# Attention block with routed experts: score visits in pairs, masks first, and another order of the blocks on three queues

**Trace summary.** The page is one execution under the profiler, slowest core; times in us unless marked ns, Lnnn a source line. Parts: engine busy times, 40 slices in busy tenths (PEclk is TensorE's granted clock), DMA queues, the critical chain, the costliest instruction groups (busy, mean ns, idle before and its releaser), DMA issues.

```text
span 2195.8 us, 46876 instructions
## 1 busy us (share of the span) xinstructions
PE 2117.7 (96%) x16008; PEld 1683.6 (77%) x16008; DVE 1657.7 (75%) x3785; ACT 1532.2 (70%) x4693; POOL 1337.9 (61%) x1957
## 2 busy tenths in 40 slices
PE   5989999999999999999999999999999999999897
PEld 4767788777777777877787787787778778777685
DVE  6887777777777777777777778777777777777665
ACT  4766777777677677767767777776777767677574
POOL 5656655576564765557656566656755575665654
PEclk8999999999999999999999999999999999999999
DMA  5112111122211221102221032110222112211135
GB/s 188 54 39 75 45 54 59 32 71 77 74 44 33 95 63 64 59 28 85 67 75 44 28 99 64 63 56 26 89 66 75 44 62 65 69 58 47 61 99 159
DMA packets 84251, 145.71 MB, mean 66 GB/s; under 512 B 9776, under 2 KB 62896, under 8 KB 83888
## 3 DMA queue, kind: packets, MB, share of 16 engines
q1 hardware_dynamic: 77872, 125.93, 17.8%
q0 software_dynamic: 6144, 16.79, 2.5%
HBM read 102.05 MB, written 40.63 MB: 65 GB/s over the span
## 4 chain that ended last, share of the span: by engine, by line
PE 85%; DVE 7%; ACT 3%; issue 2%; POOL 2%; DMA 0%; POOLq 0%; DVEq 0%
PE ps_g L679 34%; PE ps_g L777 13%; PE ps_s L754 13%; PE ps_g L768 12%; PE ps_g L741 5%; PE ps_s L757 4%; PE ps_g L785 3%; PE ps_g L706 1%; ACT prob L574 1%; DVE qk_sin L961 1%; DVE neg_max L975 1%; DVE acc L937 1%; ACT prob_t L582 1%; POOL x_dram L507 1%; DVE ss L964 1%
## 5 line engine op out<-in xcount | busy, mean ns | idle before, releaser
L488 POOL TENSOR_TENSOR qk_rot<-qk_cos,qk_sin 128x128 f32<-128x128 f32 x1024 | 474.4, 486 | 705.1 <-DVE qk_sin L961 692.7
L679 PE MATMUL ps_g<-w_qkv,xn_t 128*128 128x384 f32 (+1 forms) x3072 | 612.3, 348 | 7.9 <-DVE k_t L969 5.2
L574 ACT ACTIVATE prob<-ps_s,neg_max 128x256 f32<-128x256 f32 (+3 forms) x1024 | 535.5, 537 | 112.8 <-DVE neg_max L975 112.7
L679 PEld LDWEIGHTS ps_g<-w_qkv,xn_t 128*128 128x128 f32 x3072 | 528.5, 190 | 21.4 <-DVE k_t L969 13.3
L975 DVE TENSOR_REDUCE neg_max<-ps_s 128x2 f32<-128x512 f32 (+3 forms) x512 | 417.6, 819 | 100.2 <-PE ps_s L757 92.6
L560 ACT ACTIVATE qk_sq<-ps_g 128x256 f32<-128x256 f32 x512 | 197.2, 385 | 359.6 <-PE ps_g L679 357.1
L582 ACT ACTIVATE prob_t<-ps_g 128x512 f32<-128x512 f32 (+2 forms) x768 | 378.7, 532 | 81.5 <-PE ps_g L768 74.8
L494 POOL TENSOR_TENSOR rms_inv<-ss,neg_half 128x8 f32<-128x8 f32 x256 | 423.0, 1652 | 0.0
L768 PE MATMUL ps_g<-ident,prob 128*128 128x128 f32 x2560 | 374.7, 276 | 4.5 <-ACT prob L574 2.7
L754 PE MATMUL ps_s<-k_t,q_t 64*128 64x256 f32 (+3 forms) x3072 | 373.8, 348 | 0.0
L499 POOL TENSOR_TENSOR qk_rot<-qk_rot,rms_inv 128x256 f32<-128x256 f32 x512 | 306.9, 621 | 20.1
(11 more groups left out here) (98 smaller groups left out, 2338.0 us busy)
## 6 DMA issues: line engine op xcount, KB each, us to landing
w_tile<-w_dram SPq DMA_DIRECT2D x120, 512.0 KB, 3.6
x_rows_s<-x_dram SPq DMA_DIRECT2D x120, 128.0 KB, 2.1
y_dram<-y_rows_s SPq DMA_DIRECT2D x120, 128.0 KB, 1.7
xin<-in_x SPq DMA_DIRECT2D x16, 512.0 KB, 4.7
out<-acc SPq DMA_DIRECT2D x15, 512.0 KB, 2.9
w_dram<-w_tile SPq DMA_DIRECT2D x8, 512.0 KB, 2.9
x_dram<-xn SPq DMA_DIRECT2D x2, 1920.0 KB, 15.9
y_back<-in_expert_t SPq DMA_DIRECT2D x8, 256.0 KB, 4.4
```

The lines of the kernel that those rows point to most:

```text
L488: r = pool.tensor_tensor(rot[:, :, a, :], cos[:, :, a, :], sin[:, :, 1 - a, :], ALU.add)
L574: r = act.activation(prob[:, n % 2, h, 0:w], ps_s[n % 2][:, h, 0:w], ACT.Exp, bias=neg_max[:, i, h:h + 1], scale=1.0, accum_out=row_sum[:, ...
L679: r = pe.matmul(ps, lhs(a, c), rhs(b, c), start=(c == parts[0] and (a, b) == TERMS[0]), stop=(c == parts[-1] and (a, b) == TERMS[-1]))
```

**Starting point.**

| | us |
|---|---|
| median of 3 runs | 2210.46 (2209.58 to 2212.76) |
| profiled execution: time, span | 2197.97, 2195.8 |
| PE busy | 2117.7 (96%) |
| PEld (weight loads) busy | 1683.6 (77%) |
| DVE busy | 1657.7 (75%) |
| ACT busy | 1532.2 (70%) |
| POOL busy | 1337.9 (61%) |
| chain that ended last | PE 85%, DVE 7%, ACT 3%, issue 2%, POOL 2% |
| mean granted clock of TensorE | 0.993 |

**Task.**

```python
xn = layernorm(x)
q, k, v = split(xn @ wqkv.T)                  # 16 heads of 64
q, k = rope(rmsnorm(q, q_norm_w)), rope(rmsnorm(k, k_norm_w))
attn = softmax(where(causal, (q @ k.T) * 64**-0.5, -inf))
out = (attn @ v) @ wo.T
chosen = argmax(xn @ gate_w.T)                # one of 8 experts a row
x = x + out + xn + expert_w[chosen] @ xn
```

**Patch.** On TensorE the four score visits of a unit become two calls of two visits each: the four bf16 mask products of both visits come first (start=True), then the twelve score products. The first call stands at the head of the unit, the second behind the transposes of the first two probability tiles. The call waits until the exponentials of all earlier visits are done. The projection moves ahead of the expert tiles, the QKV of the unit after next moves ahead of the last probability transposes. On VectorE the inversion of the sums moves from the end of a unit to the head of the next, the row maxima are taken two by two, and other blocks are moved. On ScalarE the softmaxes run two by two. The order of the PSUM banks in uses() follows. The diff, cut to its core:

```diff
             def scores(u, k0):
+                n0 = NT * u + k0
+                if k0 == 0:
                     pe.wait_ge(s_qk_lo, 2 * (u + 1))
-                if n >= 2:
-                    pe.wait_ge(s_prob, 2 * (n - 1))
-                for m, (a, b) in enumerate(TERMS):
+                if n0 >= 2:
+                    pe.wait_ge(s_prob, 2 * n0)
+                for n in (n0, n0 + 1):
+                    i = ITEMS[n - NT * u]
                     for h in range(HEADS_OF_PAIR):
-                        rows = slice(h * D, (h + 1) * D)
-                        pe.matmul(ps_s[n % 2][:, h, 0:w], q_t[rows, a, tile(i)], k_t[rows, b, 0:w],
-                                  start=(m == 0), stop=(m == 2))
-                for h in range(HEADS_OF_PAIR):
-                    r = pe.matmul(ps_s[n % 2][:, h, tile(i)], ident_b[:, :], mask_b[:, :], start=False, stop=True,
+                        pe.matmul(ps_s[n % 2][:, h, tile(i)], ident_b[:, :], mask_b[:, :], start=True, stop=False,
                                   skip_group_check=True)
-                r.then_inc(s_scores, 1)
+                for n in (n0, n0 + 1):
+                    i, w = ITEMS[n - NT * u], width(n - NT * u)
+                    for m, (a, b) in enumerate(TERMS):
+                        for h in range(HEADS_OF_PAIR):
+                            rows = slice(h * D, (h + 1) * D)
+                            r = pe.matmul(ps_s[n % 2][:, h, 0:w], q_t[rows, a, tile(i)], k_t[rows, b, 0:w],
+                                          start=False, stop=(m == 2), skip_group_check=True)
+                    r.then_inc(s_scores, 1)
...
             def unit(u):     # TensorE
                 tiles = sorted_tiles(u)
+                if live(u):
+                    scores(u, 0)
                 if live(u + 1):
                     qkv(u + 1, 3)
-                if live(u):
-                    scores(u, 1)
+                for i in tiles[0:2]:
+                    transpose_xs(u, i)
                 if live(u - 1):
                     transpose_inverse(u - 1)
                     values(u - 1)
                 if live(u):
                     transpose_probs(u, 0)
+                    transpose_probs(u, 1)
                     scores(u, 2)
-                for i in tiles[0:2]:
-                    transpose_xs(u, i)
-                if live(u):
-                    transpose_probs(u, 1)
                 if turns_x(u):
                     transpose_xn(batch_of(u) + 1)
-                if live(u):
-                    scores(u, 3)
+                if projection(u):
+                    project(u)
                 for i in tiles[0:1]:
                     expert(u, i)
...
-                if projection(u):
-                    project(u)
                 if live(u):
                     transpose_probs(u, 2)
                 if live(u + 1):
                     transpose_qk(u + 1)
                 for i in tiles[1:3]:
                     expert(u, i)
+                if live(u + 2):
+                    qkv(u + 2, 0)
+                    qkv(u + 2, 1)
+                    qkv(u + 2, 2)
...
                 if live(u):
                     transpose_probs(u, 3)
-                if live(u + 2):
-                    qkv(u + 2, 0)
-                    qkv(u + 2, 1)
-                    qkv(u + 2, 2)
-                if live(u + 1):
-                    scores(u + 1, 0)
...
             def unit(u):     # ScalarE
...
                 if live(u + 1):
                     take_qkv(u + 1, 3)
+                for i in tiles[0:2]:
+                    take_xs(u, i)
                 if live(u):
                     softmax(u, 0)
+                    softmax(u, 1)
                 if live(u - 1):
                     take_inverse(u - 1)
                 if live(u):
-                    softmax(u, 1)
                     take_pt(u, 0)
-                for i in tiles[0:2]:
-                    take_xs(u, i)
+                    take_pt(u, 1)
                 if live(u - 1):
                     take_o(u - 1)
+                if turns_x(u):
+                    take_xt(batch_of(u) + 1)
                 if live(u):
                     softmax(u, 2)
-                    take_pt(u, 1)
-                if turns_x(u):
-                    take_xt(batch_of(u) + 1)
+                    softmax(u, 3)
...
                 if live(u):
-                    softmax(u, 3)
                     take_pt(u, 2)
...
                     take_qkv(u + 2, 1)
+                    take_qkv(u + 2, 2)
                 if live(u):
                     take_pt(u, 3)
-                if live(u + 2):
-                    take_qkv(u + 2, 2)
...
             def unit(u):     # VectorE
                 tiles = sorted_tiles(u)
+                if live(u - 1):
+                    invert_sums(u - 1)
                 if live(u):
+                    row_max(u, 0)
                     row_max(u, 1)
...
                 if live(u - 1):
                     normalise_o(u - 1)
                 if live(u):
                     row_max(u, 2)
...
                     row_max(u, 3)
...
+                if projection(u):
+                    take_projection(u)
+                if live(u - 1):
+                    take_o(u - 1)
...
-                if live(u):
-                    invert_sums(u)
-                if live(u + 1):
-                    row_max(u + 1, 0)
```

More of the change, by code:

```diff
@@ L298, in uses @@
                 found += ["qkv3"]
+            found += [f"xs{i}" for i in tiles[0:2]]
             if live(u - 1):
@@ L301, in uses @@
             if live(u):
-                found += ["pt0.0"]
-            found += [f"xs{i}" for i in tiles[0:2]]
-            if live(u):
-                found += ["pt1.0", "pt1.1"]
+                found += ["pt0.0", "pt1.0", "pt1.1"]
             if turns_x(u):
                 found += ["xt0", "xt1"]
-            found += [f"ex{i}" for i in tiles[0:1]] + [f"xs{i}" for i in tiles[2:3]]
             if projection(u):
                 found += ["proj"]
+            found += [f"ex{i}" for i in tiles[0:1]] + [f"xs{i}" for i in tiles[2:3]]
             if live(u):
@@ L315, in uses @@
             found += [f"ex{i}" for i in tiles[1:3]]
+            if live(u + 2):
+                found += ["qkv0", "qkv1", "qkv2"]
             if ranks_in(u) is not None:
@@ L319, in uses @@
                 found += ["pt3.0"]
-            if live(u + 2):
-                found += ["qkv0", "qkv1", "qkv2"]
             return tuple(found)
@@ L742, in transpose_qk, with scores @@
                     r.then_inc(s_qk_t, 1)
-            def scores(u, k):
-                i, w, n = ITEMS[k], width(k), NT * u + k
-                if k == 0:
+            def scores(u, k0):
+                n0 = NT * u + k0
+                if k0 == 0:
                     pe.wait_ge(s_qk_lo, 2 * (u + 1))
-                if n >= 2:
-                    pe.wait_ge(s_prob, 2 * (n - 1))
-                for m, (a, b) in enumerate(TERMS):
+                if n0 >= 2:
+                    pe.wait_ge(s_prob, 2 * n0)
+                for n in (n0, n0 + 1):
+                    i = ITEMS[n - NT * u]
                     for h in range(HEADS_OF_PAIR):
-                        rows = slice(h * D, (h + 1) * D)
-                        pe.matmul(ps_s[n % 2][:, h, 0:w], q_t[rows, a, tile(i)], k_t[rows, b, 0:w],
-                                  start=(m == 0), stop=(m == 2))
-                for h in range(HEADS_OF_PAIR):
-                    r = pe.matmul(ps_s[n % 2][:, h, tile(i)], ident_b[:, :], mask_b[:, :], start=False, stop=True,
-                                  skip_group_check=True)
-                r.then_inc(s_scores, 1)
+                        pe.matmul(ps_s[n % 2][:, h, tile(i)], ident_b[:, :], mask_b[:, :], start=True, stop=False,
+                                  skip_group_check=True)
+                for n in (n0, n0 + 1):
[6 more added lines that the diff above has]
+                    r.then_inc(s_scores, 1)
             def transpose_probs(u, k):
@@ L1005, in unit @@
                 tiles = sorted_tiles(u)
+                if live(u - 1):
+                    invert_sums(u - 1)
                 if live(u):
+                    row_max(u, 0)
                     row_max(u, 1)
+                if live(u + 1):
+                    rope_products(u + 1, 3)
+                for i in tiles[0:2]:
+                    take_xs(u, i)
+                if slots_in(u) is not None:
+                    find_slots(slots_in(u))
                 if live(u) and pair_of(u) == START_PAIR:
                     start_rows(batch_of(u))
-                if live(u + 1):
-                    rope_products(u + 1, 3)
                 if live(u + 1) and pair_of(u) == CHOOSE_PAIR:
                     choose(batch_of(u) + 1)
+                if live(u) and batch_of(u) + 1 < B and pair_of(u) == NORM_PAIR:
+                    normalise_x(batch_of(u) + 1)
                 if live(u - 1):
@@ L1017, in unit @@
                     row_max(u, 2)
```

(20 more changed lines are left out.)

**After the run.** Run time went down by 4.9%.

The changed kernel takes 2102.31 us, the median of 4 runs (2101.06 to 2106.44), against 2211.3 us before (2209.58 to 2212.76, 4 runs). The ratio is 0.9511, with a 95% interval of 0.9494 to 0.9527: 4.9% faster. The granted clock is 0.993 in both profiles, so the clock has no part in it.

What follows compares the result with a forecast made beforehand. TensorE was taken to set the time. From 2211.3 us, about 40 us less for edges, 12 us back for new waits and a few us less of waits gave 2177 us, range 2130 to 2222.

Steps and rivals of the forecast that it cites:

- TensorE's own row bounds the kernel: TensorE, busy 96% of the span, sets the time; a change pays only if it shortens TensorE's own row of work.
- halving the edges between 64-row and full-height products: Two score visits side by side on TensorE cut the edges from four to two a unit, which saves time.
- The size of that saving: Fewer edges around TensorE's score visits were to save 0.2 to 0.45 us a unit, 25 to 58 us over 128 units.
- the sum: About 40 us less, 12 us back and a few us less of waits, giving 2177 us.
- the idle spells of the weight loads: TensorE's idle time before score weights, 102.7 us, 0.2 us for each of 512 visits; not all counted as lost.
- the float32 load that now follows the visits: Behind TensorE's visits a float32 weight load replaces the short bf16 mask load; a reason to lower the saving.
- A new wait of TensorE for the later softmax: ScalarE's softmax of the 512 wide item comes later, costing TensorE 0.05 to 0.15 us a unit, 6 to 19 us.
- both engines arrive within about 0.2 us of each other: ScalarE's 1.45 us softmax against TensorE's value products (2.31 us) and transposes (about 0.6 us): nearly equal arrival.
- The waits that the new order removes: Inverting first on VectorE takes away TensorE's short waits for the sums, under 10 us.
- The strongest way to the other side: ScalarE's later softmax and the inverse hold the second transposes 0.6 us a unit: 77 us against 40 saved, 2247 us.

**Why the prediction was wrong.**

The main cause of the 109 us is that two score visits (the products of one query tile with its keys, whose operands have 64 rows) stand side by side, so that TensorE changes between products of full height and of 64 rows half as often. With everything of the change kept and only the masks put back between the two visits of a pair, the kernel took 2177.4 us instead of 2102.3 us: 75 us, 0.30 us for each of 256 pairs. The remaining 34 us, the distance of that run from the kernel before, are in the main waits of TensorE that the new order of blocks took away: in 96 units of the middle, what the distances between the starts of its products hold above their usual length fell from 36.8 to 16.3 us. Pairs with the old order of blocks were not run, so the 75 us are shown for the new order alone.

- **That TensorE's own row bounds the kernel.** Right: it is busy 96% of the span before and 97% after, and the time fell with the distance from one unit's value products to the next's, from 16.15 to 15.59 us in units without side work.
- **That halving the edges between 64-row and full-height products (the masks, transposes and QKV around a visit) saves time.** Right in mechanism. When the masks between split visits were cut to 64 rows as well, so that the height no longer changes there, the kernel took 2085.8 us, 92 us less than with masks of full height in the same places, of which about 17 us are cheaper masks. The Trainium skill, in "TensorEngine Tiling (Array Packing)", Key Properties, says that changing the tiling mode drains TensorE; the trace agrees, as a score product follows the last one of its neighbour visit of width 256 after 117 ns, a full-height mask only after 208 ns, and the way out and back costs 0.30 us. Whether this time is draining or a weight load that isn't made ahead, the traces don't part.
- **The size of that saving, 0.2 to 0.45 us a unit, 25 to 58 us, about 40 in the sum.** This term was mis-sized, and it is the step that failed first. It measured 0.56 us in a quiet unit between the two traces, 72 us over 128, and 75 us with the pairs split. I had taken off part of the idle spells of the weight loads as covered by products that still stream, and more for the float32 load that now follows the visits. The distances between the starts of products show that little was covered: twelve score products side by side take 1.25 us, while the two visits apart took 0.55 and 0.89 us, and each visit before also made the group ahead of it about 0.09 us longer (transposes of 109 ns, but 202 ns from the last one to a score product). The sum also began from too little: it took the idle spells ahead of the score weights (102.7 us) and not those ahead of the masks' weights (104.6 us), though a visit has an edge on either side. And such spells are a poor price: with the masks between the visits of a pair they came to 111.0 us for both, against 216.8 us before, while the quiet unit took 16.21 us against 16.15.
- **A new wait of TensorE for the later softmax, 6 to 19 us.** Its waits for probabilities did grow, from 2.7 to 14.3 us, but 2.6 us of that lie between 330 and 1850 us, and 11.3 us before 200 us, in its first units. That the growth over the whole trace, 11.6 us, is near the 12 us of the sum is luck: the forecast was for a wait in each unit, and it came in the first ones. The forecast that both engines arrive within about 0.2 us of each other held in the unit looked at: the softmax ended 0.22 us after the transposes began, and the first four of those don't need it.
- **The waits that the new order removes, "a few us less", under 10.** This step failed too, and in kind. I priced the order by the waits that the profile names one by one. What units with side work take above the quiet ones, those without, fell by 25.4 us in the middle 96 units, 34 us at that rate over all 128, and the two traces differ by it mostly in the units in which VectorE has side work (statistics, slots, projections): most of these took 16.8 to 17.7 us before and take 15.6 to 16.5 us now. That such waits can't be priced one by one, three runs show. In the kernel before, moving earlier the two VectorE blocks that TensorE waited for most (the taking of the projection and the inverse of the sums) gave 2211.8 against 2209.4 us, since the wait of QKV for the low part of k grew from 5.2 to 22.1 us. In the changed kernel, putting VectorE's side work back in its old places cost 73 us (2175.5 us), of which about 9 us are a lower granted clock behind the longest waits and another part can be that the old order meets a new order of banks, and the last probability transposes ahead of QKV again cost 50 us (2152.2 us).
- **The strongest way to the other side, 2247 us.** It needed 0.6 us of new wait in each unit for the later softmax and the inverse. It didn't come: between 330 and 1850 us TensorE waited 2.6 us for probabilities and 1.0 us for the inverse in all. Lateness of another kind was near, as the 73 us with VectorE's old side work show.
- **Masks first** was not priced apart. With the masks behind both visits of a pair the kernel took 2121.6 us, 19 us more, because the first row maximum waits for the second visit.

No run moved a single block of VectorE's side work. In the run with all of it put back, the first transpose of k came late by about 18 us in the units with row statistics, 15 us in those with slots and 11 us in those with normalising, over 96 units.

**What to carry to other kernels.**

Where TensorE bounds a kernel, count how often its products change between full height and 64 rows, and price an edge by the distance between the starts of the products around it, not by busy time and not by the idle time of the weight loads. Put products of one height side by side, even those of different items, and give helper products such as masks the height of their neighbours where they can have it. Then go over the other engines' order again: a wait that is removed alone may only move to the next bank, and a part of an order may be worth something only beside the others.

**What was not expected of the hardware.**

A mask product of bf16 between float32 score products costs next to nothing when it has 64 rows as well: 0.04 us for two of them, with 3 to 4 ns between the starts of the two, as they lie on different halves. The same two masks with 128 rows took 0.21 us to the next score product (1001.95 to 1002.16), and the way into them another 0.1 us (208 instead of 117 ns behind the last score product of width 256). The Trainium skill, in "TensorE: Matmul & The Clock Gate", in its part on packing small matmuls, says that products on different row groups run at the same time, about 4 ns apart; the starts here agree.

It need not be the height that changes. From the last transpose of the inverse, of full height and 128 columns of weights, to the first value product, of full height and 64 columns of weights, it takes 203 ns in the kernel before and after, while the transposes start 109 ns apart; to a score product of 64 rows it was 202 ns. So the way into this edge, one in each unit, is as dear, and the change left it where it was.
